# Decay exponents of four heads as one product over all 128 rows, with zeros in the rows of other chunks

### What does this kernel compute?

```python
def segsum(a):
    T = a.shape[-1]
    c = jnp.cumsum(a, axis=-1)
    d = c[..., :, None] - c[..., None, :]
    mask = jnp.tril(jnp.ones((T, T), dtype=bool))
    return jnp.where(mask, d, -jnp.inf)
...
L = jnp.exp(segsum(Ab))
Yd = jnp.einsum('bcln,bcsn,bhcls,bcshp->bclhp', C, B, L, Xd)
states = jnp.einsum('bcln,bhcl,bclhp->bchpn', B, decay_states, Xd)
Yo = jnp.einsum('bcln,bchpn,bhcl->bclhp', C, states, jnp.exp(Acum))
return (Yd + Yo).reshape(b, l, h, p)
```

### Which lines change?

`cT` gets a copy for each chunk, with zeros in the 96 rows of the other chunks, so it can be the left side by itself. The right side `er` holds, for each head, -1 in the rows of that head's parts (from the host, spread by GpSimd in the new step `fill_er`), and in three more rows of each chunk the parts of c[l], written there by 12 transfers from `cT`; the rows of `cT` facing them hold ones. One product of 512 columns then gives c[l] - c[s] for four heads. `take_parts` becomes four copies of 32 rows each. The zeros for the warm-up products are read with a stride of zero, and `back` and `scl` move into a shared space, to make room. In the list of steps only `fill_er` is new.

```diff
     "gpsimd": """
-        fills group_rstd group_rstd weight_low group_rstd normalise weight_low tap0_add group_rstd tap0_add
+        fills group_rstd group_rstd fill_er weight_low group_rstd normalise weight_low tap0_add group_rstd tap0_add
...
-        selb = sb("selb", [P, 2, W_SEG], BF16)
+        er = sb("er", [P, HEADS, 2, P], BF16)
...
-        cT = sb("cT", [P, 2, P], BF16)
+        cT = sb("cT", [P, 2, Q, P], BF16)
...
+            sy.wait_ge(parts_taken, Q)
+            sy.wait_ge(er_filled, 1)
+            for t in range(Q):
+                for p in range(3):
+                    row = er[t * ROWS + 3 * HEADS + p:t * ROWS + 3 * HEADS + p + 1].rearrange("r h d l -> r (h d l)")
+                    sums = cT[t * ROWS + p * HEADS:t * ROWS + (p + 1) * HEADS, :, t, :]
+                    sy.dma_start(row, sums).then_inc(er_loaded[t], 16)
...
             def front_e(n):
-                pe.wait_ge(parts_taken, 1)
+                for one in er_loaded:
+                    pe.wait_ge(one, 3 * 16)
                 for half in range(2):
                     take(e_bank(half), e_taken, 2 * n + half + 1)
+                    pe.matmul(e_bank(half)[:].rearrange("p (h l) -> p h l", l=P), cT[:, direction(n), chunk(n), :],
+                              er[:, half * HEADS // 2:(half + 1) * HEADS // 2, direction(n), :],
+                              start=True, stop=False, skip_group_check=True)
                     pe.matmul(e_bank(half)[:].rearrange("p (h l) -> p h l", l=P), identb[:],
                               negmask[:, direction(n), :].unsqueeze(1).to_broadcast([P, HEADS // 2, P]),
-                              start=True, stop=False, skip_group_check=True)
-                    for h in range(HEADS // 2):
-                        i = chunk(n) * HEADS + half * HEADS // 2 + h
-                        pe.matmul(e_bank(half)[:, h * P:(h + 1) * P], selb[:, 0, i:i + 1].to_broadcast([P, P]),
-                                  cT[:, direction(n), :], start=False, stop=False, skip_group_check=True)
-                    lo = chunk(n) * HEADS + half * HEADS // 2
-                    pe.matmul(e_bank(half)[:].rearrange("p (h l) -> p h l", l=P), cT[:, direction(n), :],
-                              selb[:, 1, lo:lo + HEADS // 2].unsqueeze(2).to_broadcast([P, HEADS // 2, P]),
                               start=False, stop=True, skip_group_check=True).then_inc(e_ready, 1)
...
                 v.tensor_copy(identb[:], ident).then_inc(consts_made, 1)
-                v.tensor_copy(selb[:, 0, :], c("sel")).then_inc(consts_made, 1)
-                v.tensor_scalar(selb[:, 1, :], c("sel"), -1.0, None, ALU.mult).then_inc(consts_made, 1)
...
                 dve.wait_ge(parts_turned, 1)
-                v.tensor_copy(cT[:], dt_bank[:, 0:P].bitcast(BF16).rearrange("p (d l) -> p d l", d=2)).then_inc(parts_taken, 1)
+                dve.wait_ge(parts_cleared, 1)
+                for t in range(Q):
+                    rows = slice(t * ROWS, (t + 1) * ROWS)
+                    v.tensor_copy(cT[rows, :, t, :],
+                                  dt_bank[rows, 0:P].bitcast(BF16).rearrange("p (d l) -> p d l", d=2)).then_inc(parts_taken, 1)
...
-                g_.memset(pc[:], 0.0).then_inc(fills_made, 1)
+                g_.memset(pc[:, :, 0:3 * HEADS], 0.0).then_inc(fills_made, 1)
+                g_.memset(pc[:, :, 3 * HEADS:3 * HEADS + 3], 1.0).then_inc(fills_made, 1)
+                g_.memset(pc[:, :, 3 * HEADS + 3:], 0.0).then_inc(fills_made, 1)
+                g_.memset(cT[:], 0.0).then_inc(parts_cleared, 1)
...
+            def fill_er(i):
+                pool.wait_ge(cb_loaded, 16)
+                g_.tensor_copy(er[:], c("nsel").unsqueeze(2).unsqueeze(3).to_broadcast([P, HEADS, 2, P])).then_inc(er_filled, 1)
```

More of the change, by code:

```diff
@@ L126 @@
     "vector": """
[L127 to L136, removed]
@@ L137 @@
-        decayed_yo make_m make_y tap0 xs_dt new_state tap1 tap2 tap0 tap2 decayed_yo tap0 make_y xs_dt make_m
-        new_state decayed_yo xs_dt make_y make_m xs_dt new_state make_m decayed_yo xs_dt make_y decayed_yo
-        make_y make_u new_state make_m make_m decayed_yo make_u xs_dt make_y new_state x2_stats x2_aggr
-        round_mean decayed_yo round_amax make_u round_scale round_inv round_div make_y round_exp round_back
-        round_magic round_tie round_add round_sub x2_stats x2_aggr round_mean make_u round_amax round_scale
@@ L142 @@
[L142 to L146, removed]
+        statistics statistics dve_normalise dve_normalise dve_normalise dve_normalise take_lo weight_low take_lo
@@ new lines @@
+        constants weight_low statistics tap1 tap1 group_shift tap2 tap1 tap2 statistics take_lo take_lo weight_round
+        own_front weight_round tap2 weight_round tap1 group_shift tap1 tap2 tap2 tap0 statistics tap1 take_lo tap2
+        take_lo group_shift weight_round tap1 weight_round tap2 weight_round tap1 take_lo tap1 take_lo tap2 take_lo
+        tap2 tap1 tap0 tap2 take_dt own_front abs_dt tap1 soften tap2 soften tap1 soften tap2 soften tap0 tap1 soften
+        tap2 soften tap1 soften tap2 soften tap1 soften own_front soften tap2 soften tap1 soften tap2 soften tap0
@@ new lines @@
+        soften tap1 sum_later sum_later tap2 sum_later sum_later tap1 sum_later sum_later tap2 tap1 tap1 take_sums
+        tap2 tap2 tap0 light_weight weigh weigh weigh weigh weigh weigh weigh tap1 weigh tap2 weigh take_parts
+        take_state weigh weigh weigh tap1 tap1 tap2 tap2 tap1 xs_dt take_state xs_dt make_m tap1 tap2 tap2 decayed_yo
+        new_state make_y make_m tap1 decayed_yo make_m make_y tap0 xs_dt new_state tap1 tap2 tap0 tap2 decayed_yo tap0
+        make_y xs_dt make_m new_state decayed_yo xs_dt make_y make_m xs_dt new_state make_m decayed_yo xs_dt make_y
@@ new lines @@
+        decayed_yo make_y make_u new_state make_m make_m decayed_yo make_u xs_dt make_y new_state x2_stats x2_aggr
+        round_mean decayed_yo round_amax make_u round_scale round_inv round_div make_y round_exp round_back
+        round_magic round_tie round_add round_sub x2_stats x2_aggr round_mean make_u round_amax round_scale x2_stats
+        round_inv x2_aggr round_div round_mean round_exp round_amax round_magic round_scale round_back round_inv
+        round_tie round_div round_add round_exp x2_stats round_sub x2_aggr round_magic round_mean round_amax round_tie
@@ L147 @@
+        round_scale round_back round_inv round_add round_div round_back round_exp round_magic round_sub round_tie
+        tail_out round_add round_sub tail_out dequant_last tail_out tail_out""",
     "scalar": """
@@ L182 @@
 for _name, _w in (("ident", P), ("upto", P), ("one", P), ("from_", P), ("after", P), ("before", P),
-                  ("sel", W_SEG), ("conv_w", len(CONVS) * TAPS), ("conv_b", len(CONVS)),
+                  ("nsel", HEADS), ("conv_w", len(CONVS) * TAPS), ("conv_b", len(CONVS)),
                   ("dskip", 2 * JI), ("dtbias", SETS * HEADS), ("alog", SETS * HEADS), ("takes", 2 * LIGHT),
@@ L216, in bimamba_fp6_kernel @@
         identb = sb("identb", [P, P], BF16)
-        idle = sb("idle", [P, DI // 2])
-        selb = sb("selb", [P, 2, W_SEG], BF16)
+        idle = sb("idle", [P, P // 2])
+        er = sb("er", [P, HEADS, 2, P], BF16)
         negmask = sb("negmask", [P, 2, P], BF16)
@@ L288, in bimamba_fp6_kernel @@
         uT, at = cut(space_a, at, 2, JI, P)
+        back, at = cut(space_a, at, 2, NB)
+        scl, at = cut(space_a, at, 2, NB)
         cvl, _ = cut(space_b, 0, 2, JL, SEG)
@@ L334, in bimamba_fp6_kernel @@
         amax = sb("amax", [P, 2, NB])
-        scl = sb("scl", [P, 2, NB])
         rinv = sb("rinv", [P, 2, NB])
-        back = sb("back", [P, 2, NB])
         banks = [ctx.enter_context(nc.psum_tensor(f"bank{i}", [P, DI], F32)) for i in range(8)]
@@ L377, in bimamba_fp6_kernel @@
         parts_step, parts_turned, parts_taken = sem("parts_step"), sem("parts_turned"), sem("parts_taken")
+        parts_cleared = sem("parts_cleared")
+        er_filled, er_loaded = sem("er_filled"), [sem(f"er_loaded{t}") for t in range(Q)]
         act_center_made, pool_center_made = sem("act_center_made"), sem("pool_center_made")
@@ L405, in bimamba_fp6_kernel @@
         out_stored = [sem("out_stored0"), sem("out_stored1")]
-        CONSTS = 6
+        CONSTS = 4
         WARM_UPS = 19
         LATER_STEPS = 3 + Q - 1
+        ROWS = P // Q
         TILES = [Q, Q, Q, Q + 1]
@@ L611, in keep_warm @@
                 for _ in range(3):
-                    pe.matmul(wide_bank[:], zeros[:, 0:P], zeros, start=True, stop=True)
+                    pe.matmul(wide_bank[:].rearrange("p (t c) -> p t c", t=Q), zeros, wide_zeros, start=True, stop=True)
             def products(place, left, right, last=True):
@@ L727, in turn_parts @@
                 pe.wait_ge(parts_step, 5)
-                take(dt_bank, parts_taken, 1)
+                take(dt_bank, parts_taken, Q)
                 hb = dt_bank[:, 0:P].bitcast(BF16)
@@ L893, in _ @@
```

(12 more changed lines are left out.)

### Where does the old version spend its time?

How to read it: one execution, slowest core, us unless ns; L and a number is a source line. 1 busy time by engine, 2 the same in 40 slices (tenths; PEclk the granted TensorE clock), 3 DMA queues, 4 the chain that set the end, 5 groups by cost and what they waited for, 6 DMA issues and landing times.

```text
span 156.4 us, 2741 instructions; the slowest of 8 cores (155.2 to 156.4 us)
## 1 busy us (share of the span) xinstructions
PE 140.9 (90%) x811; PEld 102.8 (66%) x811; DVE 129.5 (83%) x277; ACT 106.2 (68%) x171; POOL 93.7 (60%) x116
## 2 busy tenths in 40 slices
PE   6849768998998996999999999999999999999574
PEld 2239646756785663865566677776876886987342
DVE  1389999999999999945786999999467588999972
ACT  3045979999999999599988972389995541142030
POOL 2123599989943003275633359799999893677340
PEclk9999999999999999999999999999999999999999
DMA  4999920000000000000000000000000000000012
GB/s 128 205 306 343 322 109 0 4 0 2 0 0 0 2 4 2 0 0 0 4 0 0 0 4 0 2 0 2 4 0 0 0 4 0 0 0 2 2 65 73
DMA packets 2607, 6.23 MB, mean 40 GB/s; under 512 B 288, under 2 KB 1056, under 8 KB 2592
## 3 DMA queue, kind: packets, MB, share of 16 engines
q1 hardware_dynamic: 2592, 6.04, 12.8%
HBM read 5.52 MB, written 0.52 MB: 39 GB/s over the span
## 4 chain that ended last, share of the span: by engine, by line
PE 48%; issue 13%; DVE 13%; POOL 10%; ACT 10%; DMA 4%; SPq 1%; DVEq 0%; POOLq 0%; ACTq 0%
PE bank L619 9%; PE bank L757 7%; PE bank L833 7%; DMA space_x<-x_light 4%; PE bank L809 3%; PE bank L817 3%; PE bank L748 3%; DVE bank L1062 3%; POOL space_a L1541 2%; ACT bank L1345 2%; ACT space_a L1315 2%; PE bank L796 2%; PE bank L782 2%; PE bank L799 2%; PE bank L791 2%
## 5 line engine op out<-in xcount | busy, mean ns | idle before, releaser
L1521 POOL TENSOR_TENSOR space_o<-space_o,tap 128x512 f32<-128x512 f32 x11 | 14.1, 1285 | 21.0 <-ACT tap L1359 18.5
L619 PE MATMUL bank<-xnh,wih 128*128 128x512 f32 (+1 forms) x50 | 19.4, 388 | 3.9 <-DVE space_o L1062 1.6
L619 PE MATMUL bank<-xnl,wih 128*128 128x512 f32 (+1 forms) x50 | 17.9, 358 | 0.0
L619 PE MATMUL bank<-xnh,wil 128*128 128x512 f32 (+1 forms) x50 | 17.9, 358 | 0.0
L1345 ACT ACTIVATE bank<-bank,cb 128x512 f32<-128x512 f32 x21 | 15.6, 758 | 0.2
L833 PEld LDWEIGHTS bank<-space_x,space_a 128*128 128x128 f32 x128 | 15.0, 192 | 0.6 <-issue 0.5
L833 PE MATMUL bank<-space_x,space_a 128*128 128x64 f32 x128 | 15.2, 272 | 0.0
L619 PEld LDWEIGHTS bank<-xnh,wih 128*128 128x128 f32 x50 | 9.4, 188 | 8.1 <-issue 5.7
L1091 DVE TENSOR_TENSOR space_x<-bank,wl 128x512 f32<-128x512 f32 x12 | 8.1, 688 | 6.6 <-PE bank L757 4.8
L1400 ACT ACTIVATE space_a<-bank 128x512 f32<-128x512 f32 x16 | 9.0, 594 | 6.2 <-PE bank L799 6.2
L1062 DVE SCALAR_TENSOR_TENSOR bank<-space_a,cb,bank 128x512 f32<-128x512 f32 x18 | 13.1, 739 | 0.0
(11 more groups left out here) (215 smaller groups left out, 406.7 us busy)
## 6 DMA issues: line engine op xcount, KB each, us to landing
space_x<-x_light SPq DMA_DIRECT2D x2, 512.0 KB, 8.3
cb<-cblock SPq DMA_DIRECT2D x1, 640.0 KB, 9.7
space_o<-w_in_t SPq DMA_DIRECT2D x1, 520.0 KB, 9.3
space_x<-x_light SPq DMA_DIRECT2D x2, 256.0 KB, 4.4
space_o<-w_in_t SPq DMA_DIRECT2D x1, 512.0 KB, 7.1
xo<-x_own SPq DMA_DIRECT2D x1, 512.0 KB, 10.5
wo<-w_out_t SPq DMA_DIRECT2D x1, 512.0 KB, 8.7
out<-space_a SPq DMA_DIRECT2D x4, 128.0 KB, 1.7
```

Source lines behind the costliest of these rows:

```text
L619: done = pe.matmul(place, left[a](kk), right[b](kk), start=(at == 0), stop=(at == len(pairs) - 1))
L1521: g_.tensor_tensor(conv_of(k), conv_of(k), tap[:, i % 2, :], ALU.add).then_inc(pool_conv_done, 1)
```

### How fast was the old version?

| what | before |
|---|---|
| time, median of 3 | 174.97 us |
| the profiled execution: span of the slowest core (7) | 156.4 us |
| spans of all cores | 155.2 to 156.4 us |
| TensorE busy | 140.9 us, 90% |
| VectorE busy | 129.5 us, 83% |
| ScalarE busy | 106.2 us, 68% |
| GpSimd busy | 93.7 us, 60% |
| granted TensorE clock, core 7 | 1.000 |
| a store of the output, 128 KB, from issue to landing | 1.7 us |
| GpSimd memset of 128x448 f32 | 0.47 us |
| GpSimd group_rstd of the second segment starts | 16.82 us |

### What was expected?

The prediction took TensorE as the chain from 84 to 124 us, with VectorE lacking idle time until 108.64 us. Terms of 2.0 + 0.5 - 0.6 made it 1.9 us slower: 176.6 us, range 174.6 to 178.2 us.

### What happened to the run time?

The kernel now needs 2.5% less time.

The kernel took 171.12 us (170.08 to 171.15, 4 executions), beside 174.86 us (174.51 to 175.34, 4 executions) before, on the same chip: a ratio of 0.975, 95% interval 0.970 to 0.980. It is faster, by about 2.5%.

What follows compares the result with a forecast made beforehand.

Steps and rivals of the forecast that it cites:

- 1.9 us of changes: Whole kernel: 2.0 us for transfers plus 0.5 us at the start minus 0.6 us of gains, so slower.
- what six `front_e` save: TensorE before 108 us: the saving is eaten by the wait for `make_m` on VectorE, which has no idle time.
- The 0.6 us of gains: Gains that remain in the sum, from one `front_e` behind the `make_m` wait and smaller VectorE copies.
- one more `front_e` behind the wait: On the chain behind the wait for `make_m`: one `front_e` with fewer products gains 0.44 us.
- two small VectorE copies: At 12.7 us on VectorE: two small copies less may give 0.2 us.
- issues of 0.41 us: The 12 transfers after `take_parts`: if each issue takes 0.41 us, the last goes out near 85.2 us, landing at 86.9.
- a halt of 3 us: TensorE before the first `front_e`, due at 83.9 us, stands still for 3 us until the transfers land.
- 2 us of it at the end: `take_state`, at 88.52 us on VectorE without slack, comes about 2 us later, for good; 2.0 us in the sum.
- `fill_er` takes 2.1 to 5.3 us: GpSimd near the start: writing 2048 elements per row takes 2.1 us at the memset's rate, 5.3 us at `weight_low`'s.
- 0.5 us at the end: `weight_low` moves by 1.5 us or more, the chain's `group_rstd` at 16.82 us by 0 to 2; 0.5 taken.

### Why the forecast failed, and what it had right

**The main cause of the measured gain** is that the low clock on single pairs of cores no longer comes up; the path itself became longer. The time is that of the slowest of eight cores. Before the change, in 36 of 44 executions at least one pair of neighbouring cores (a low pair) had TensorE at a mean granted clock of 0.81 to 0.89; these cores needed 171.4 us in the median, the others 155.8 us. After it, none of 80 cores in 10 executions did. If the change had no effect on that, all ten would be among the 18 executions of 54 without a low pair by a chance of about 2 in a million. So the gain of 3.7 us comes from the slowest core: it needed 171.8 us in the median where there was a low pair before, and needs 169.2 us now (168.0 to 170.2 us), and the time lies up to 2.4 us above it. Compared without low pairs, the change makes the kernel slower by 12 us: 158.97 to 171.0 us. The forecast had this direction, and it missed the size by far: it said 1.9 us.

**The step that failed** is the very first: the forecast took the profiled span of 156.4 us for what the time of 174.97 us is made of, called TensorE's clock 1.000, and summed 1.9 us of changes onto the time. The 18.6 us between the two were in view, and no term of the forecast asks what they are; a slower clock on some cores wasn't in it. In every execution whose spans were listed, the time is only 1.7 to 2.4 us above the slowest span, so the timed executions must have had spans of about 173 us, and another limit: in a trace with a low die (the kernel before, with a halt of TensorE added at 84 us) TensorE of a low core is granted 0.81 of its clock from 16 to 174 us, and from 97 to 165 us its VectorE waits 13.4 us for TensorE, the halt aside, where that of a core at full clock waits 7.2 us. Fewer products count there: with one product less the span of a low pair fell from 171.4 to 168.4 us (one execution).

**What the change does to the low pairs.** A low pair was seen in 36 of 44 executions before. Taking 3.5 us of products away, and nothing else, left low pairs in 1 of 6 executions (9 of 11 in the kernel before on the same chip). GpSimd's early copy alone left them in 2 of 6 (9 of 11). The kernel after with the old products had them in 2 of 7 (11 of 11). The halt of TensorE alone left them in 7 of 8 and then 3 of 3. So the halt doesn't make them rarer, and fewer products do (by chance about once in 57 times). For the copy alone six executions are too few (once in 14); counted together with the kernel after with the old products, which has the copy too, they were in 4 of 13 (20 of 22 in the kernel before beside them), so something besides the products counts, and the copy is the likeliest. With both parts they were seen in 1 of 14 executions, that one without the halt. How is argued, not shown: in the one trace of a low die the 0.81 sets in between 14 and 16 us. There TensorE is busy 2.98 of 3.00 us (14 to 17 us, a low core), and in the kernel after, where GpSimd's copy makes it wait, 0.03 to 1.73 us on all eight cores. That fits a trigger there, but it can't be the whole of it: in the profiled execution of the kernel before, it was busy 2.93 to 3.00 us on all eight, and no core became low. Why products that run from 84 us on should act on something that sets in before 20 us stays open too.

The Trainium skill, "TensorE: Matmul & The Clock Gate", Part 1, section "Seeing it yourself", has a peak-current limiter that takes a whole die to 13/16 of the clock once three of its cores run dense matmuls. By that rule the clock would be 0.8125, on all four cores of a die; the one trace, with die 1 at 0.81, agrees. The listed clocks of the other executions don't agree on the extent: in 24 of the 36 executions the low cores were one pair alone, two cores of a die, while the other two of the die had a mean of 0.96 or more. Here the measurement decides.

**The products.** The forecast said that VectorE, without a gap from 84.6 to 108.6 us, eats what six `front_e` save. That held at full clock: with one product less the stretch from `make_m` to the next `decayed_yo` is 4.27 us and its wait 2.47 us, to the hundredth as before, and the cores' spans did not fall (156.9 for 155.8 us); with the old products put back into the kernel after they are 167.4 for 167.1 us. The 0.6 us of gains (one more `front_e` behind the wait, two small VectorE copies) didn't show. Instead 0.7 us are lost behind it: with fewer products GpSimd's `gate` starts 0.1 to 0.2 us ahead of VectorE's `make_u`, which then takes 1.67 to 1.70 us, where before `make_u` started first and took 0.75 us. In the traces without a low pair that holds on all eight cores of each of seven kernels, and only the products decide it. The other 0.4 of the 1.1 us weren't settled.

**The transfers.** Forecast: issues of 0.41 us, a halt of 3 us, 2 us of it at the end. Measured: 0.72 us from issue to issue, so that 12 take 8 us; TensorE stands still for 6.2 us and then runs for some us at 1.2 GHz (0.56 from 92 to 95 us). The halt added to the kernel before alone costs 7.6 us (155.8 to 163.4 us). The forecast had the halt and its cause right and the price of an issue wrong (it took that of one load at the start, where five of 14 loads took 0.61 to 1.56 us), and it had no term for the slower products behind the halt; it put 2.0 us for what is 7.6 us. The four copies that feed the transfers take 1.23 us where one took 0.28 us, and cost 0.6 us on VectorE.

**The early copy.** Forecast: `fill_er` takes 2.1 to 5.3 us and pushes GpSimd's next steps, 0.5 us at the end. Measured: 1.89 us, and 2.5 us at the end (155.8 to 158.3 us with the copy alone), on a path that the forecast didn't have: on the slowest core of the kernel after, VectorE's copy of 128x128 beside it took 1.93 us for 0.22 us and ended with it, VectorE's subtraction of the weights' rounded part behind it came 2.2 us later, and TensorE waited 3.1 us for it (1.8 us on core 2 with the copy alone). The Trainium skill, "SBUF — State Buffer", section "SBUF: two separate sides", has one pair of ports that GpSimd shares, as an exclusive lock, with those VectorE instructions that use both ports for one tensor or read two tensors from SBUF: whoever starts first holds it for the whole instruction, and "the other fully blocks". By that rule VectorE's copy, which started 0.04 us behind GpSimd's, would end with it; the trace agrees, 15.06 us for 14.98 us.

Halt, early copy, the four copies and the longer `make_u` add up to 7.6 + 2.5 + 0.6 + 0.7 = 11.4 us, for 11.3 us measured outside of low pairs; the terms come from different kernels, so part of that agreement is luck. With the old products put back, the 0.7 us don't show in the spans, as the old products take 0.85 us longer in the first `front_e` behind the halt (2.51 for 1.66 us, at half the clock).

### What carries over to other kernels?

Before a sum is made, lay the time beside the span of the profile, with the granted clock of every core: where they lie 18 us apart and the same kernel otherwise shows 2 us, the profile is of another kind of execution than the times, and another engine may be the limit there. On eight cores the slowest one counts, so how often a core falls to a lower clock can outweigh all that a change does to the path. A row of small transfers is priced by its issues, one after the other, with the engine's slower products behind the wait added; and a copy on GpSimd is priced on VectorE too. An engine with time to spare that gets faster can also cost time, where it turns round which of two others starts first: here 0.7 us.

### What did the runs show of the hardware?

- A granted clock of 0.81, between the two levels of 2.4 and 1.2 GHz: in the one trace steady from 16 to 174 us, but for the halt and the half clock behind it. Mean clocks of 0.81 to 0.89 came on one pair of cores (24 of 36 executions), two pairs (9) or three (3), with spans of 171.4 us for 155.8 us.
- SyncE needs 0.68 us to issue a transfer of 4 KB from 8 rows in runs of 256 bytes to one row, and 0.61 to 0.63 us where the runs are of 512 bytes and go to four rows; of 14 loads at the start nine took 0.33 to 0.44 us and five 0.61 to 1.56 us.
- A halt of TensorE of 5.2 us, with the half clock behind it, costs 7.6 us.
- GpSimd spreads 2048 elements into bf16 in 1.89 us (0.92 ns each), and VectorE's 0.22 us copy takes as long beside it.
- A VectorE instruction of 0.75 us that reads SBUF takes 1.67 to 1.70 us where a GpSimd product of 1.27 us started just ahead of it.
